# A second attention with its keys on the partitions

## The chip, the cores and the metric

The kernel runs on one core of one Trainium2 chip. The metric is device time in microseconds (us). Before the change three runs gave 1378.04, 1372.76 and 1374.49 us, a median of 1374.49 us. One further execution was profiled; its own time was 1377.02 us and the span of its trace is 1375.2 us.

## The reference, cut to what matters

The program is two transformer layers over x (4 x 256 tokens of 256 numbers): cross attention, a mixture of experts, a second cross attention, a second mixture of experts. The change touches only the second cross attention. It has 16 heads of 16 numbers and, unlike the first, treats the batch as one sequence: all 1024 queries see all 2048 keys. Its operands are rounded to 8 bits in the usual fake way:

```python
q = _fq_sym(q, axis=-1)          # per query and head: round(q/s)*s, s = max|q|/127
k = _fq_sym(k, axis=-1)          # per key and head
v = _fq_sym(v, axis=2)           # per column, over all 2048 keys
attn = softmax(q @ k.T)          # (16 heads, 1024 queries, 2048 keys)
attn = _fq_unsigned(attn, axis=-1)   # round(255 * attn / max) per query
out = attn @ v                   # then the heads side by side, out @ Wp + bp
```

The largest weight of a query must be known before any of its weights can be rounded, so both kernels compute every score twice: once to find the maximum ("look"), once to take the exponential. The exponential is scaled so that the largest becomes 255; adding 1024 on the way to a 16-bit float rounds it to a whole number.

## The kernel before, in words

Each stage is a function that writes one instruction list per engine; the engines run their lists in order and meet only at semaphores, so the order in which a list is written is the order of the work. Stages end with a meeting of all engines.

`keys1_block` projects the keys and values of one batch at a time (four turns of a loop), rounds the keys on VectorE, splits the rounded keys into three bf16 parts whose sum is the fp32 key (the lines of `stage`, with a fourth part of zeros), and TensorE turns them so that `k_stack` holds, for each pair of heads, 64 partitions per head (4 parts of 16 numbers) by 2048 keys. `queries1_block` does the same for the queries, in two halves; here the parts are three equal copies of the rounded integers, and their scale stays apart in `q_scale`. TensorE's transposes wait for VectorE's `stage_done` / `staged`, and ScalarE copies each turned bank into the stack.

`attention1_block` puts queries on the partitions. Its unit is a half: one tile of 128 queries, one head, 1024 of the 2048 keys; 8 tiles x 32 halves = 256 halves, 32 unrolled inside a loop over the tiles. GpSimd copies the queries of a head into `queue`, whose other head's rows are zero, so that all 128 rows of the array are used. For each half: TensorE writes the look scores (2 matmuls of 512 columns, L1512) and VectorE reduces each 512 to its maximum (L1628); five halves later TensorE writes the scores again (L1502), ScalarE takes the exponential of 1024 with bias, scale and a running sum (L1606), GpSimd rounds it to f16 (L1586), TensorE turns it in 8 transposes (L1526) into one bank, ScalarE and VectorE in turn take that bank back to SBUF as bf16 without the 1024 (L1617, L1675), and TensorE multiplies with the values, 8 matmuls of 16 columns (L1518). At the third half of each tile VectorE finishes the tile before: divides by the sums, multiplies by the scale of the values (`finish`).

For comparison inside the same program: `attention0_block`, which isn't changed, already has its keys on the partitions. Its `weigh` (L557) is four fp32 matmuls that use 32 columns of the array each, one head beside the other, between matmuls that use all 128 columns.

Of the kernel before, what the change touches and what calls it, by code (L numbers as in the profile page):

```python
# [1213 lines left out]
def keys1_block(nc, sh, dram, sem):  # L1214
# [9 lines left out]
    with ExitStack() as ctx:  # L1224
# [8 lines left out]
        stage = sb("stage", [P, KH, 4, HD], BF16)  # L1233
# [6 lines left out]
        rstd, xn = sb("rstd", [P, NT]), sb("xn", [P, NT, D])  # L1240
# [6 lines left out]
        STEPS = 10  # L1247

        with nc.Block() as block:
# [23 lines left out]
            def _(pe):  # L1273
# [14 lines left out]
                with pe.Fori(0, BATCH) as b:  # L1288
# [3 lines left out]
                    for n in range(TB):  # L1292
                        pe.wait_ge(stacked, b * TB + n + 1)
                        for j in range(2 * KT):
                            hp, kt = 2 * n + j // KT, j % KT
                            at = kt * H + 2 * hp
                            last = pe.transpose(turn[n % 2][:, j * P:(j + 1) * P],
                                                stage[:, at:at + 2, :, :].rearrange("p h a d -> p (h a d)"),
                                                sh.ident_bf[:, :])
                        last.then_inc(turned, 1)  # L1300

            @block.scalar
            def _(act):
# [3 lines left out]
                with act.Fori(0, BATCH) as b:  # L1307
                    for n in range(TB):
                        act.wait_ge(turned, b * TB + n + 2)
                        act.activation(sh.k_stack[:, 2 * n:2 * n + 2, bass.ds(b * KEYS, KEYS)],  # L1310
# [4 lines left out]
            def _(dve):  # L1315
# [9 lines left out]
                dve.wait_ge(stage_set, 1)  # L1325
                dve.sem_inc(kv_read, KT)
                with dve.Fori(0, BATCH) as b:
# [14 lines left out]
                    dve.wait_ge(kv_read, KT + (b + 1) * KT)  # L1342
                    step(dve.tensor_reduce(scale[:, :], keys[:, :, :], AX.X, ALU.max, apply_absolute_value=True))
# [4 lines left out]
                    step(dve.tensor_tensor(scaled[:, :, :], scaled[:, :, :], over(scale), ALU.mult))  # L1348
                    dve.wait_ge(turned, b * TB + 1)
                    step(dve.tensor_copy(stage[:, :, 0, :], scaled[:, :, :]))  # L1350
                    step(dve.tensor_tensor(parts[:, :, :], scaled[:, :, :], stage[:, :, 0, :], ALU.subtract))
# [12 lines left out]
                vstep(dve.tensor_scalar(sh.v_int[:, :, :], values[:, :, :], MAGIC, -MAGIC, ALU.add, ALU.add))  # L1364


def queries1_block(nc, sh, sem):

    with ExitStack() as ctx:
# [10 lines left out]
        with nc.Block() as block:  # L1380
# [29 lines left out]
            def _(dve):  # L1410
# [8 lines left out]
                step(dve.memset(stage[:, :, 3, :], 0.0))  # L1419
                for half in range(2):  # L1420
# [10 lines left out]
                    dve.sem_inc(staged, 1)  # L1431
                step(dve.tensor_scalar(sh.q_scale_neg[:, :, 0], sh.q_scale[:, :, 0], -1.0, None, ALU.mult))


def attention1_block(nc, sh, sem):
# [8 lines left out]

    HK = NK * P // 2  # L1450
    KH = NK // 2
    HALVES = 2 * H
    LOOK, SCORE = 5, 2
    CHUNKS = HK // 512
    SLOTS = 4
    with ExitStack() as ctx:
        def sb(n, shape, dt=F32):
            return ctx.enter_context(nc.sbuf_tensor(f"{n}_a1", shape, dt))

        exps = [sb(f"exps{i}", [P, HK]) for i in range(4)]  # L1460
        rounded = [sb(f"rounded{i}", [P, HK], F16) for i in range(4)]
        turned = [sb(f"turned{i}", [P, HK], BF16) for i in range(4)]
        most = sb("most", [P, 2, 2 * CHUNKS])
        top = sb("top", [P, 1])
        offset = sb("offset", [P, SLOTS, 1])
        sums = sb("sums", [P, 2, HALVES, 1])
        total, raw = sb("total", [P, H]), sb("raw", [P, H, HD])

        queue = sb("queue", [P, H, P], BF16)
        look = ctx.enter_context(nc.psum_tensor("look", [P, HK], F32))  # L1470
        score = [ctx.enter_context(nc.psum_tensor(f"score1_{i}", [P, HK], F32)) for i in range(2)]
        turn = ctx.enter_context(nc.psum_tensor("turn_a1", [P, HK], F16))
        out = ctx.enter_context(nc.psum_tensor("out_a1", [P, D], F32))
        look_done, most_done, offset_done = sem("look_done"), sem("most_done"), sem("offset_done")
        score_done, exp_done, round_done = sem("score_done_a1"), sem("exp_done_a1"), sem("round_done")
        turn_done, copy_done, pv_done = sem("turn_done"), sem("copy_done"), sem("pv_done_a1")
        tile_read, init, top_done, fin_step = sem("tile_read"), sem("init_a1"), sem("top_done"), sem("fin_step")

        queue_turn, queue_ready, queue_set = sem("queue_turn"), sem("queue_ready"), sem("queue_set")
        HB = 4  # L1480
        BLOCKS = H // HB

        def tile_of(t, n):

            return (t + n // HALVES) % NT if n >= HALVES else t

        with nc.Block() as block:  # L1490
            @block.tensor
            def _(pe):
                def product(bank, n, j):

                    h, c = n % HALVES // 2, n % 2
                    return pe.matmul(bank[:, j * 512:(j + 1) * 512], queue[:, h, :],  # L1496
                                     sh.k_stack[:, h // 2, c * HK + j * 512:c * HK + (j + 1) * 512],
                                     start=True, stop=True)

                def scores(n):  # L1500
                    for j in range(CHUNKS):
                        last = product(score[n % 2], n, j)  # L1502
                    last.then_inc(score_done, 1)

                def scores_to_reduce(t, n):
                    for j in range(CHUNKS):
                        if isinstance(t, int) and n == 0:
                            product(look, n, j).then_inc(look_done, 1)
                            continue
# [305 lines left out]
```

## Time and profile before

| | us |
|---|---|
| runs (median of 3) | 1374.49 |
| profiled execution, its own time | 1377.02 |
| span of its trace | 1375.2 |
| second attention's keys and values (533.0 to 627.4) | 94.4 |
| second attention's queries (627.4 to 650.2) | 22.8 |
| second attention itself (650.2 to 1158.7) | 508.5 |

All times within the trace are counted from the span's start. Over the whole span TensorE's matmuls are busy 80%, VectorE 70%, ScalarE 57%, GpSimd 37%. The second attention itself is over a third of the program; almost no data moves in it. A busy TensorE isn't a full one: matmuls overlap, and their ends are modelled, so it is the distance from one start to the next that is read as the price of a matmul in a row of such.

### The profile page before, as it was taken

Reading aid. Unit: us, or ns where it says so; the run is one execution under the profiler, and the core shown is the slowest. Engines: PE = TensorE matmul, PEld = TensorE weight load, DVE = VectorE, ACT = ScalarE, POOL = GpSimd, SP = SyncE. Lnnn points to the kernel's source line nnn. Section 1 sums busy time; section 2 is a strip of 40 time slices with the busy share of each in tenths; the row PEclk is TensorE's granted clock in tenths of the full one; section 3 lists DMA queues with packets and bytes.
Section 4 is the critical chain, followed back from the end, with each engine's and each line's share of the span. In section 5 each row is a group of like instructions: output and inputs, shape, how many; then the busy total and the mean of one; then the engine's idle time right before and its main releaser. Section 6 shows DMA issues by size and latency. Waiting matters only on the chain. (4 is left out here: it accounts for less than half of the span.)

```text
span 1375.2 us, 29895 instructions
## 1 busy us (share of the span) xinstructions
PE 1097.0 (80%) x9686; PEld 822.9 (60%) x9686; DVE 962.0 (70%) x1933; ACT 779.3 (57%) x1234; POOL 507.3 (37%) x533
## 2 busy tenths in 40 slices
PE   2899954599999984654798989889898988459993
PEld 1655543479999973543355555555555556348993
DVE  6122246358888737897688888899998987636874
ACT  1366621127777611122598989889898986113770
POOL 5266633400000031310365656566565653340004
PEclk7599985799999987875899999999999999569997
DMA  3666661317777520100000000000000000141883
GB/s 138 164 175 169 172 223 58 120 45 221 227 223 223 175 58 31 46 0 1 1 2 0 0 0 0 0 0 0 0 0 0 0 0 0 46 145 47 266 263 97
DMA packets 81978, 114.75 MB, mean 83 GB/s; under 512 B 9488, under 2 KB 52112, under 8 KB 81552
## 3 DMA queue, kind: packets, MB, share of 16 engines
q1 hardware_dynamic: 78144, 104.78, 25.7%
q0 software_dynamic: 3072, 8.39, 1.9%
q10 hardware_dynamic: 720, 1.06, 0.2%
q8 instruction: 22, 0.36, 0.1%
q14 instruction: 20, 0.16, 0.0%
HBM read 87.98 MB, written 26.21 MB: 83 GB/s over the span
## 5 line engine op out<-in xcount | busy, mean ns | idle before, releaser
L1628 DVE TENSOR_REDUCE most_a<-look 128x1 f32<-128x512 f32 x522 | 334.2, 680 | 8.8 <-PE look L1496 8.4
L1586 POOL TENSOR_SCALAR rounded_a<-exps_a 128x1024 f16<-128x1024 f32 x256 | 269.7, 1054 | 190.9 <-ACT exps_a L1606 162.0
L1606 ACT ACTIVATE exps_a<-score,offset_a,q_scale 128x1024 f32<-128x1024 f32 x258 | 307.7, 1201 | 3.1 <-PE score L1496 3.0
L1496 PE MATMUL look<-k_stack,queue_a 128*128 128x512 bf16 x522 | 183.8, 395 | 45.0 <-DVE most_a L1628 40.9
L1526 PEld LDWEIGHTS turn_a<-ident_half,rounded_a 128*128 128x128 f16 x2056 | 133.5, 99 | 88.0 <-issue 38.8
L1526 PE MATMUL turn_a<-ident_half,rounded_a 128*128 128x128 f16 x2056 | 159.5, 221 | 17.2 <-DVE turned_a L1675 12.1
L1617 ACT ACTIVATE turned_a<-turn_a 128x1024 bf16<-128x1024 f16 x128 | 131.0, 1023 | 56.8 <-PE turn_a L1526 56.8
L1496 PE MATMUL score<-k_stack,queue_a 128*128 128x512 bf16 x516 | 156.8, 386 | 0.0
L978 POOL DMA_INDIRECT xn_f<-expert_rows_out,place_f x16 | 15.5, 969 | 321.0 <-DMA expert_rows_out<-rows_out_f 316.7
L1675 DVE TENSOR_SCALAR turned_a<-turn_a 128x1024 bf16<-128x1024 f16 x128 | 88.3, 690 | 51.9 <-PE turn_a L1526 51.9
L1518 PEld LDWEIGHTS out_a<-v_int,turned_a 128*128 128x128 bf16 x2064 | 88.4, 97 | 48.6 <-issue 3.3
L1131 DVE TENSOR_TENSOR weights_lo_f<-weights_raw_f,weights_hi_f 128x768 fp32r<-128x768 f32 x113 | 108.2, 958 | 0.1
L1496 PEld LDWEIGHTS look<-k_stack,queue_a 128*128 128x128 bf16 x522 | 45.9, 98 | 99.4 <-DVE most_a L1628 81.2
L522 POOL TENSOR_SCALAR probs<-probs,exp_max_now,exp_min 128x1024 f32<-128x1024 f32 x64 | 78.0, 1226 | 70.7 <-ACT probs L650 70.6
L1081 ACT ACTIVATE weights_hi_f<-weights_raw_f 128x768 fp32r<-128x768 f32 x113 | 94.7, 838 | 0.0
L1148 DVE TENSOR_TENSOR hid_f<-silu_f,up_f 128x512 f32<-128x512 f32 x32 | 22.0, 687 | 98.8 <-ACT silu_f L1095 42.0
L1518 PE MATMUL out_a<-v_int,turned_a 128*128 128x16 bf16 x2064 | 89.1, 170 | 0.9 <-ACT turned_a L1620 0.9
L650 ACT ACTIVATE probs<-score 128x1024 f32<-128x1024 f32 x64 | 63.8, 1023 | 31.2 <-PE score L549 31.2
L229 PE MATMUL gate_f<-rows_hi_f,weights_hi_f 128*128 128x256 f32 x280 | 78.8, 282 | 2.3 <-DVE x L1161 2.3
L229 PE MATMUL gate_f<-rows_hi_f,weights_lo_f 128*128 128x256 f32 x280 | 79.0, 282 | 0.0
L229 PE MATMUL gate_f<-rows_lo_f,weights_hi_f 128*128 128x256 f32 x280 | 78.9, 282 | 0.0
L1023 PE MATMUL y_f<-weights_hi_f,hid_hi_f 128*128 128x256 f32 x218 | 63.7, 292 | 0.0
(297 smaller groups left out, 2605.9 us busy)
## 6 DMA issues: line engine op xcount, KB each, us to landing
weights_raw_f<-in_gu_f SPq DMA_DIRECT2D x125, 256.0 KB
weights_raw_f<-in_d_f SPq DMA_DIRECT2D x125, 128.0 KB
keys<-flat_k_halves SPq DMA_DIRECT2D x40, 256.0 KB, 4.8
rows_in_f<-expert_rows_in SPq DMA_DIRECT2D x34, 256.0 KB, 3.3
expert_rows_out<-rows_out_f SPq DMA_DIRECT2D x32, 256.0 KB, 3.2
flat_k_halves<-flat_k SPq DMA_DIRECT2D x20, 256.0 KB, 2.4
queries<-flat_q_halves SPq DMA_DIRECT2D x80, 64.0 KB, 2.5
expert_rows_in<-blank_o SPq DMA_DIRECT2D x1, 4608.0 KB, 14.9
```

The source lines that it names most:

```text
L229: last = pe.matmul(out, a, b, start=start and c == 0 and n == 0, stop=stop and c == C - 1 and n == 2, skip_group_check=not check)
L522: pool.tensor_scalar(probs[i][:, :, :], probs[i][:, :, :], exp_max_now[:, i:i + 1], sh.exp_min[:, 0:1], ALU.min, ALU.max).then_inc(clip_do ...
L1081: act.activation(hi[s][:, :], raw[s][:, :], ACT.Copy).then_inc(w_hi_done, 1)
L1131: dve.tensor_tensor(lo[s][:, :], raw[s][:, :], hi[s][:, :].bitcast(F32), ALU.subtract).then_inc(w_lo_done, 1)
L1496: return pe.matmul(bank[:, j * 512:(j + 1) * 512], queue[:, h, :], sh.k_stack[:, h // 2, c * HK + j * 512:c * HK + (j + 1) * 512], start=T ...
L1518: last = pe.matmul(out[:, h * HD:(h + 1) * HD], turned[n % 4][:, k * P:(k + 1) * P], sh.v_int[:, c * KH + k, h * HD:(h + 1) * HD], start=c ...
L1526: last = pe.transpose(turn[:, k * P:(k + 1) * P], rounded[n % 4][:, k * P:(k + 1) * P], sh.ident_half[:, :])
L1586: pool.tensor_scalar(rounded[n % 4][:, :], exps[n % 4][:, :], 1.0, SHIFT, ALU.mult, ALU.add).then_inc(round_done, 1)
L1606: act.activation(exps[n % 4][:, :], score[c][:, :], ACT.Exp, bias=offset[:, h % SLOTS, :], scale=sh.q_scale[:, tile_of(t, n) * H + h, :], ...
L1617: act.activation(turned[(n - 1) % 4][:, :], turn[:, :], ACT.Copy, bias=-SHIFT).then_inc(copy_done, 1)
L1628: dve.tensor_reduce(most[:, n // 2 % 2, at:at + 1], look[:, j * 512:(j + 1) * 512], AX.X, ALU.max).then_inc(most_done, 1)
L1675: dve.tensor_scalar(turned[(n - 1) % 4][:, :], turn[:, :], -SHIFT, None, ALU.add).then_inc(copy_done, 1)
```

## The change

The second attention is written anew with keys on the partitions. A group is one pair of heads and half of the queries (512); 16 groups. A step is 128 keys of a group; 16 steps to a group, 256 steps in all, written out without a loop.

- In a step TensorE multiplies the turned integer keys of one head (`ki_stack`, 64 rows of the array) with 512 queries (`q_now`), and the other head with the other 64 rows: 128 keys by 512 queries for each head, each head in one bank of its own. ScalarE takes the exponential, one instruction of 512 per head, scaled by the key's scale (per partition). The queries carry their scale and, in the fourth part, the shift that makes the largest weight 255, so no bias and no running sum are left in the exponential.
- GpSimd rounds both heads of a step at once (1024 wide, to f16), and there are no transposes of weights and no copies of them: the rounded weights are the moving operand of the second product, the values (32 columns per head: 16 numbers, 16 zeros) the stationary one. Every second step TensorE does this for two steps and two heads, 4 matmuls of 512 columns, each in 32 columns of the array, and another 4 with a tile of -1024, which take the 1024 out again.
- The sums are a product too: every other second step, `sum_col` (32 columns, one of them ones) with the fp32 exponentials, 4 fp32 matmuls of 512 columns in the four column groups.
- The look scores stay with queries on the partitions, 21 units ahead: one unit is 128 queries by 512 keys of both heads, and VectorE reduces both heads in one instruction of 1024. There are two look buffers of two banks, two score banks, two output banks.
- Once per group: GpSimd works out the shifts (6 small instructions), TensorE turns the group's queries (4 transposes), VectorE copies them to `q_now`; ScalarE copies the finished output bank, TensorE folds and turns it (4 fp32 matmuls), VectorE divides by the sums, GpSimd multiplies by the scale of the values.
- `keys1_block` also stages and turns the integer keys with the inverse scale in the fourth part: 8 instead of 4 rounds of 8 transposes and copies per batch, one more ScalarE instruction (3072 wide), five more small VectorE instructions, two more memsets at its start, and `v_int` has rows of 32 f16.
- `queries1_block` also keeps the scaled queries in three bf16 parts (`q_stage`): six more VectorE instructions per half.

The order on TensorE, from the diff:

```diff
+                for step in range(STEPS + 3):
+                    if step < STEPS:
+                        scores(step, 0)
+                    if step >= 3 and step % 2:
+                        sums(step - 3)
+                    if step < STEPS:
+                        scores(step, 1)
+                        if step + AHEAD < GROUPS * UNITS:
+                            look_scores(step + AHEAD)
+                    if step >= 4 and step % 2 == 0:
+                        weigh(step - 4)
+                    if step % CHUNKS == TURN_AT and step // CHUNKS + 1 < GROUPS:
+                        turn_queries(step // CHUNKS + 1)
+                    if step % CHUNKS == OUT_AT and step > CHUNKS:
+                        fold_out(step // CHUNKS - 1)
+                fold_out(GROUPS - 1)
```

and its parts:

```diff
+                def look_scores(n):
+                    (p, half), at = pair_half(n // UNITS), look_place(n)
+                    t, kc = half * HALF + n % UNITS // KT, n % KT
+                    if at >= 2:
+                        pe.wait_ge(look_read, at - 1)
+                    for h in range(2):
+                        rows = slice(64 * h, 64 * h + 64)
+                        last = pe.matmul(look[at % 2][:, h, :], sh.q_stack[rows, t * PAIRS + p, :],
+                                         sh.k_stack[rows, p, kc * 512:(kc + 1) * 512], start=True, stop=True)
+                    last.then_inc(look_done, 1)
...
+                def scores(step, h):
+                    group, c = step // CHUNKS, step % CHUNKS
+                    if step:
+                        pe.wait_ge(exp_done, 2 * step - 1 + h)
+                    if c == 0 and h == 0:
+                        pe.wait_ge(look_read, turn_place(group) + 1)
+                    rows = slice(64 * h, 64 * h + 64)
+                    pe.matmul(score[h][:, :], sh.ki_stack[rows, group % PAIRS, c * P:(c + 1) * P],
+                              q_now[group % 2][rows, :], start=True, stop=True).then_inc(score_done, 1)
+
+                def sums(first):
+                    group = first // CHUNKS
+                    pe.wait_ge(exp_done, 2 * first + 4)
+                    if first % CHUNKS == 0 and group >= 2:
+                        pe.wait_ge(out_taken, group - 1)
+                    for i in range(2):
+                        for h in range(2):
+                            rows = slice((2 * i + h) * ROW, (2 * i + h + 1) * ROW)
+                            last = pe.matmul(out[group % 2][rows, :], sum_col[:, :],
+                                             exps[(first + i) % EXPS][:, h, :],
+                                             start=first % CHUNKS == 0, stop=False, skip_group_check=True)
+                    last.then_inc(sums_done, 1)
+
+                def weigh(first):
+                    group, c = first // CHUNKS, first % CHUNKS
+                    pe.wait_ge(round_done, first + 2)
+                    for shifted in (True, False):
+                        for i in range(2):
+                            for h in range(2):
+                                rows = slice((2 * i + h) * ROW, (2 * i + h + 1) * ROW)
+                                last = pe.matmul(out[group % 2][rows, :], sh.v_int[:, c + i, 2 * (group % PAIRS) + h, :],
+                                                 rounded[(first + i) % ROUNDED][:, h, :] if shifted else back[:, :],
+                                                 start=False, stop=c == CHUNKS - 2 and not shifted, skip_group_check=True)
+                    last.then_inc(pv_done, 1)
```

In `keys1_block`, per batch, and in `queries1_block`, per half:

```diff
+                    act.wait_ge(ints_ready, b + 1)
+                    act.wait_ge(turned, b * 2 * TB + 1)
+                    act.activation(stage_int[:, :, 0:3, :], scaled[:, :, :].unsqueeze(2).to_broadcast([P, KH, 3, HD]),
+                                   ACT.Copy).then_inc(ints_staged, 1)
...
+                    step(dve.tensor_copy(stage_int[:, :, 3, 0:3], thrice(inverse)))
+                    step(dve.tensor_tensor(rest[:, :], inverse[:, :], stage_int[:, :, 3, 0], ALU.subtract))
+                    step(dve.tensor_copy(stage_int[:, :, 3, 3:6], thrice(rest)))
+                    step(dve.tensor_tensor(stage_int[:, :, 3, 6:9], thrice(rest), stage_int[:, :, 3, 3:6], ALU.subtract))
...
+                    now, parts = queries[:, own, :], sh.q_stage[:, own, :, :]
+                    step(dve.tensor_scalar(now, now, MAGIC, -MAGIC, ALU.add, ALU.add))
+                    step(dve.tensor_tensor(now, now, scale.unsqueeze(2).to_broadcast([P, TH // 2, HD]), ALU.mult))
+                    step(dve.tensor_copy(parts[:, :, 0, :], now))
+                    step(dve.tensor_tensor(now, now, parts[:, :, 0, :], ALU.subtract))
+                    step(dve.tensor_copy(parts[:, :, 1, :], now))
+                    step(dve.tensor_tensor(parts[:, :, 2, :], now, parts[:, :, 1, :], ALU.subtract))
```

## Rows read from the trace of the kernel before

**Rows 1.** Busy time by stage: us, then busy us and instructions per engine, granted clock.
```profile
533.00:627.40 94.40, 48.87 (x264) 38.60 (x264) 82.28 (x108) 19.18 (x22) 19.73 (x11) 0.75 0.09 28
627.40:650.20 22.80, 14.92 (x112) 13.46 (x112) 14.24 (x24) 7.75 (x8) 0.00 (x0) 0.65 0.00 1
650.20:1158.70 508.50, 444.88 (x5182) 269.43 (x5182) 444.24 (x959) 439.49 (x646) 299.91 (x329) 0.97 0.00 0
```

**Rows 2.** Costliest groups, attention: count, busy us, mean ns, idle before by releaser.
```profile
L1628 DVE TENSOR_REDUCE most_a<-look 128x1 f32<-128x512 f32 x522 | 334.2, 680 | 8.8 <-PE look L1496 8.4
L1586 POOL TENSOR_SCALAR rounded_a<-exps_a 128x1024 f16<-128x1024 f32 x256 | 269.7, 1054 | 190.9 <-ACT exps_a L1606 162.0
```

**Rows 3.** Timeline of two halves, TensorE: start us, length us, instruction, count.
```profile
723.64 0.39 PE L1496 MATMUL look<-k_stack,queue_a 128*128 128x512 bf16 x1 [0.33 <-DVE most_a L1628]
724.07 0.59 PE L1496 MATMUL score<-k_stack,queue_a 128*128 128x512 bf16 x2
724.50 0.61 PE L1526 MATMUL turn_a<-ident_half,rounded_a 128*128 128x128 f16 x8
727.27 0.39 PE L1496 MATMUL look<-k_stack,queue_a 128*128 128x512 bf16 x1 [0.33 <-DVE most_a L1628]
```

**Rows 4.** One line by itself: count, ns min/median/max, first and last start.
```profile
L1648 DVE COPY raw_a<-out_a x9: 411/412/415, 675.8 to 1157.2; 128x256 f32<-128x256 f32 x9
```

**Rows 5.** Timeline in the first attention: score, waiting exponential; fp32 weights in a row.
```profile
102.10 0.70 PE L549 MATMUL score<-queries,keys 128*128 128x512 f32 x2
102.84 1.02 ACT L650 ACTIVATE probs<-score 128x1024 f32<-128x1024 f32 x1 [0.37 <-PE score L549]
...
104.70 0.27 PE L229 MATMUL proj<-w_lo,ctx_hi 128*128 128x128 f32 x1
104.81 0.27 PE L229 MATMUL proj<-w_hi,ctx_lo 128*128 128x128 f32 x1
```

**Rows 6.** VectorE in the stretch of rows 3: the last two reduces before 727.27.
```profile
726.53 1.28 DVE L1628 TENSOR_REDUCE most_a<-look 128x1 f32<-128x512 f32 x2
```

**Rows 7.** More lines by themselves, columns as before.
```profile
L210 ACT ACTIVATE xt_hi<-kv x4: 597/597/597, 542.7 to 545.3; 128x512 fp32r<-128x512 f32 x4
L1343 DVE TENSOR_REDUCE scale_k<-keys_k x4: 1220/1220/1221, 555.5 to 600.1; 128x64 f32<-128x1024 f32 x4
L145 POOL CAST ident_bf<-ident x1: 289/289/289, 1.6 to 1.6; 128x128 bf16<-128x128 f32 x1
L1663 DVE MEMSET rounded_a<- x1: 912/912/912, 651.8 to 651.8; 128x1024 f16 x1
```

**Rows 8.** Timeline in the first attention around one L557 block, two windows.
```profile
101.01 0.40 PE L549 MATMUL score<-queries,keys 128*128 128x512 f32 x1
101.33 0.42 PE L557 MATMUL out<-probs,values 128*32 128x256 f32 x4
...
101.33 0.64 PE L557 MATMUL out<-probs,values 128*32 128x256 f32 x8
101.90 0.20 PEld L566 LDWEIGHTS proj<-ident,outs 128*128 128x128 f32 x2 [0.41 <-issue]
```

**Rows 9.** Timeline of the keys: one batch, then the start of the stage.
```profile
567.14 3.77 ACT L1310 ACTIVATE k_stack<-turn_k 128x1024 bf16 x4 [21.29 <-PE turn_k L1297]
574.84 0.69 DVE L1350 CAST stage_k<-scaled_k 128x1024 bf16<-128x1024 f32 x1
575.57 1.23 DVE L1351 TENSOR_TENSOR parts_k<-scaled_k,stage_k 128x1024 f32<-128x1024 f32 x1
578.28 3.24 DVE L1353 TENSOR_TENSOR stage_k<-parts_k,stage_k 128x1024 bf16<-128x1024 f32 x1
...
546.63 0.48 DVE L1324 MEMSET stage_k<- 128x512 uint32 x1
547.32 0.47 PE L229 MATMUL kv<-w_hi,ctx_hi_k 128*128 128x512 f32 x1 [2.10 <-DVEq L1326]
```

**Rows 10.** Timeline of the queries: VectorE's last instruction of the stage.
```profile
644.95 0.23 DVE L1432 TENSOR_SCALAR q_scale_neg<-q_scale 128x128 f32<-128x128 f32 x1 [0.16 <-DVE stage_q L1429]
```

More of the change, by code:

```diff
@@ L1469, in attention1_block @@
[L1469 to L1474, printed above, removed]
-        score_done, exp_done, round_done = sem("score_done_a1"), sem("exp_done_a1"), sem("round_done")
@@ L1476, in attention1_block @@
[L1476 to L1488, printed above, removed]
+        exps = [sb(f"exps{i}", [P, 2, QW]) for i in range(EXPS)]
@@ new lines, in attention1_block @@
+        rounded = [sb(f"rounded{i}", [P, 2, QW], F16) for i in range(ROUNDED)]
+        q_now = [sb(f"q_now{i}", [P, QW], BF16) for i in range(2)]
+        most = [sb(f"most{i}", [P, HALF, 2, UNITS // HALF]) for i in range(2)]
+        top, shift, rest = (sb(n, [P, HALF, 2]) for n in ("top", "shift", "rest"))
+        taken, recip, back = sb("taken", [P, QW]), sb("recip", [P, HALF, 2]), sb("back", [P, QW], F16)
+        sum_col, fold = sb("sum_col", [P, ROW]), sb("fold", [P, 2 * ROW])
+        look = [ctx.enter_context(nc.psum_tensor(f"look{i}", [P, 2, 512], F32)) for i in range(2)]
@@ L1492, in _ @@
             def _(pe):
[L1493 to L1503, printed above, removed]
@@ new lines, in turn_queries @@
+                def turn_queries(group):
+                    (p, half), at = pair_half(group), turn_place(group)
+                    pe.wait_ge(look_read, at - 1)
+                    pe.wait_ge(shift_set, 6 * group + 6)
+                    bank = look[at % 2][:, 0, 0:QW // 2].bitcast(BF16)
+                    for t in range(HALF):
+                        row = (half * HALF + t) * H + 2 * p
+                        last = pe.transpose(bank[:, t * P:(t + 1) * P],
+                                            sh.q_stage[:, row:row + 2, :, :].rearrange("p h a d -> p (h a d)"),
+                                            sh.ident_bf[:, :])
+                    last.then_inc(look_done, 1)
@@ new lines, in fold_out @@
+                def fold_out(group):
+                    at = out_place(group)
+                    pe.wait_ge(look_read, at - 1)
+                    pe.wait_ge(out_taken, group + 1)
+                    for t in range(HALF):
+                        last = pe.matmul(look[at % 2][:, 0, t * 2 * ROW:(t + 1) * 2 * ROW], taken[:, t * P:(t + 1) * P],
+                                         fold[:, :], start=t == 0, stop=True, skip_group_check=True)
+                    last.then_inc(look_done, 1)
```

358 lines of the change are left out of this document (178 added, 180 removed).

## The prediction

> **What bounds the kernel now.** I read the busy time by stage first, then the costliest groups, then the timeline of one stretch. The second attention takes 508.5 us at a granted clock of 0.97, nearly all of it at the higher level [rows 1]. TensorE, VectorE and ScalarE are each busy 439 to 445 us of it, GpSimd 300, so no single engine is full and the chain between them counts. The timeline repeats every 3.63 us (723.64 to 727.27) for two halves [rows 3]. The look matmul that opens the period waits for VectorE's reduce, and the costliest group of the stage is that reduce, 522 of 680 ns [rows 2, 3]. 128 pairs of halves by 3.63 make 465 us. The rest: a tile takes (1157.2 - 675.8) / 8 = 60.2 us [rows 4], where 16 pairs would take 58.1, and the stage needs 27 us more to start and end.
>
> The new kernel also has 256 steps, each with as many scores as a half. So the question is what two steps cost.
>
> **The prices.** A bf16 matmul of 512 columns: two of them start 0.43 us before what follows, so 0.215 each in a row, and one alone is recorded with 0.39 [rows 3]. From a matmul's end to ScalarE's start 0.04 (102.10 + 0.70, 102.84) [rows 5]. From VectorE's end to the matmul it releases 0.06 (726.53, then 0.60 between the two reduces and 0.68 for the second is 727.21) [rows 3, 6]; I use 0.05 for ScalarE's release too. An instruction of 512 on ScalarE 0.60 [rows 7], which I take for the exponential; the trace's exponentials of 1024 without a running sum are 1.02 [rows 5], so 0.5 to 0.65 bounds it.
>
> Four column groups: in the first attention the first four records of a block last 0.42 together and all eight 0.64 [rows 8], so the second four start 0.22 to 0.24 after the first. An fp32 matmul is two records, each of 256 columns; 0.42 for four is hardly more than one score matmul's 0.40 in the row above, so four heads cost what one does. For 512 columns I take twice the streaming, 0.45 a pass: 0.93 for a block of sums, with its staggered starts. The f16 block of 4 x 512 columns isn't in the trace: 0.215 if its loads are hidden, 0.24 if not (0.24 taken), 0.86 if the groups ran one after the other.
>
> The Trainium skill, TensorE: Matmul & The Clock Gate, section Measured speedup vs the span model, speaks against the full overlap: it gives 3.07 for four row tiles and 2.38 for three column tiles. By 4 / 3.07 each block of four would cost 1.3 times as much, 0.42 us more in two steps, some 54 us in all. By the 0.42 above the trace doesn't agree, so the sum goes by the row; the rule stays as a small rival.
>
> A change of the array's cut: the L557 block starts 0.32 after the last 512-column score, which streams 0.215, so 0.11 to go in, plus 0.02 for its first load; the next load waits until 0.57 after the block's start, 0.09 after its two passes [rows 8]. The new kernel changes between 64 rows and 32 columns, which the trace doesn't have. Bounds: nothing (if those two cuts can follow each other freely) to 0.25 (if both wait for the recorded end of 0.39). I take 0.13 in and 0.11 out, the row that it is nearest to.
>
> Two heads on 64 rows each: no such matmul in the trace. Between side by side (like the column groups, starts 0.01 apart) and one after the other (0.215), I take side by side, since the column groups do it. The Trainium skill, TensorEngine Tiling (Array Packing), section Theoretical Speedup, says up to twice for 64 rows; no run here shows it, and otherwise the sum is 27 us more.
>
> **Two steps of the new kernel,** in TensorE's written order from the odd step on:
> - scores of head 0: 0.215
> - change to columns 0.13, sums 0.93, change back 0.11
> - scores of head 1, then the wait: head 1's score bank is free for the next step only after its exponential: 0.39 + 0.04 + 0.60 + 0.05 = 1.08. Beside it run one look (0.43) and the next head 0 (0.215); 0.44 is idle
> - head 1 with the next look: 0.43
> - change 0.13, weigh 2 x 0.24 + 0.02 = 0.50, change 0.11
>
> Sum 3.64, against 3.63 for the same work before. The other engines are hidden: VectorE 2 x 1.22 by [rows 7] = 2.44, GpSimd 2 x 1.05 = 2.1 [rows 2], ScalarE 4 x 0.60 = 2.4. The reduces, the transposes and the copies of weights that go away are no longer what is late; in their place TensorE's queue is: the sums stand between the two heads' scores, the weigh behind the look, and all wait in order, so ScalarE waits for scores in every step. 128 x 3.64 = 466.
>
> Per group: the fold is 4 fp32 matmuls of two records, with fp32 weights of 128 columns 0.11 apart [rows 5], 0.88 and a change 0.13; the turn of the queries is 4 transposes, 0.3 at most (eight last 0.61 [rows 3]), 0.4 with its change; GpSimd's six small instructions (under 0.29 each by [rows 7]; 0.25 taken) lie ahead of it. Together 1.4, 16 times: 22. The shift itself starts three steps ahead, 5 us, and is hidden; if GpSimd lagged it would stop TensorE, up to 1.5 a group.
>
> Start: before the first exponential VectorE must reduce 16 units (1.13 apart: 0.60 for 512 in [rows 6], plus 0.53), then maximum 0.2, GpSimd's six 1.5 and their hand-overs 0.4, turn and take 0.7, three more units 3.4: 26 with the first score. End 2 to 3, given back by the last 21 steps without looks and the first without sums. Attention: 466 + 22 + 26 = 514, 5 us more than 508.5.
>
> **The keys.** At the start two more memsets stand before VectorE's release of the first projection, which begins right after the present one (546.63 + 0.48, then 547.32 [rows 9]): 0.48 and, for 4096 f16, 2.0 (as uint32, 4 x 0.48) to 3.7 (4 x 0.91 [rows 7]); 3.3 together. Per batch VectorE adds five small instructions of 0.2 to 0.35 (0.23 for 128 elements [rows 10]), 1.4: 5.6 in four batches. The eight rounds of transposes and copies (8 x 0.94, by four in 3.77 [rows 9]) end some 7 us after the staging, VectorE's next writing of `stage` comes 8.8 after it (574.84 against the batch's start near 566), so this wait costs nothing; if it did, 2 a batch. GpSimd's split moves some 3 us later and no longer meets the staging, which it stretches now (3.24 instead of 1.23 [rows 9]): 0 to -5; -1 taken. The wider `v_int` -0 to +2, nothing taken. +8, bounds +2 to +16.
>
> **The queries.** Six more VectorE instructions per half, 3 x 0.69 + 3 x 1.23 [rows 9] with hand-overs 6.0. The first six delay the second half: +6. The second six run beside the last transposes and copies, from 645.0 to 650.2 [rows 1, 10], and stick out by 1: +7.
>
> **Sum.** +5 + 8 + 7 = +20 on the profiled execution, 1377 to 1397. That execution is 2.5 above the median of the three runs, so 1395 for the median.
>
> **The rivals.**
> 1. The changes of the cut cost little (faster). Place: four changes in every two steps; price 0.48 x 128 = 61 us, and nothing else of the sum changes. For it: the trace has no change between rows and columns. Against: every change of cut that it has waits. From below 0.067 a change on average the kernel is faster by over 0.5%; at half price 1364, at none 1334.
> 2. The two 64-row heads run one after the other: +0.215 in two steps, 27 us: 1422. For it: nothing in the trace runs on 64 rows; against: column groups overlap.
> 3. The blocks of four overlap only in part (1449 by the page's factor), or the f16 blocks not at all: 2 x 0.64 in two steps, 1550. Against: [rows 8].
> 4. The stage runs at the lower clock level, as parts of the queries do (0.65, [rows 1]): every streaming term doubles, about 1.1 a step, 1670. Against: the attention now holds 0.97 with 445 busy us of 508, the new TensorE streams 2.7 of 3.64.
>
> **How the numbers follow.** A difference within 0.5% (7 us) is about what a measurement can't tell from none. The forecast (two steps at 3.5 to 3.8): 0.50, of which 0.11 lies within 0.5% and 0.39 slower. Rival 1: 0.32, of which 0.30 faster and 0.02 within. Rival 2: 0.12. Rivals 3 and 4: 0.06. So faster 0.30, the same 0.13, slower 0.57. The forecast's own range is 1377 to 1415 (0.15 us in two steps is 19). The range for 8 in 10, 1340 to 1440, takes in rival 1 but for changes at nearly nothing, and rival 2 with some delay on top.
>
> **What would show it.** In the changed kernel: two steps 3.64 apart; ScalarE idle for scores, about 1.2 of 3.64; the four sums' records within 0.03 of each other and the second four 0.45 later; looks of two heads within 0.02; a gap of 0.1 after each block; the first exponential 26 us into the attention; the keys 102 and the queries 30 us long. It is wrong if the two heads' records start 0.2 apart (rival 2), if score follows weigh without a gap (rival 1), or if VectorE or GpSimd, not TensorE's order, is what the scores wait for.

## The result, and the profile after

The changed kernel takes 1391.3 us (four runs, 1388.49 to 1398.0) against 1374.1 us of the kernel before: 1.0127 times as long, 95% interval 1.0086 to 1.0169. The whole interval lies above 1, so the kernel is slower, by 0.9 to 1.7%. The forecast was 1395, slower. The profiled execution has a span of 1389.1 us, 13.9 more than before.

Where this went is read from the busy time by stage. For the changed kernel, keys, queries and attention, columns as in [rows 1]:

```profile
539.50:643.30 103.80, 58.78 (x392) 45.89 (x392) 89.04 (x130) 44.74 (x42) 19.87 (x11) 0.80 0.08 25
643.30:673.60 30.30, 14.68 (x112) 13.31 (x112) 26.67 (x37) 7.76 (x8) 0.00 (x0) 0.66 0.00 1
673.60:1181.00 507.40, 417.25 (x3264) 97.62 (x3264) 321.45 (x320) 334.27 (x529) 296.69 (x372) 0.97 0.00 1
```

The keys are 9.4 us longer, the queries 7.5, the attention is 1.1 shorter: +15.8. The stages around them, which nobody touched, also differ between the two executions: the part ahead of the keys takes 539.5 us instead of 533.0, the part behind the attention 207.6 instead of 215.9. In the profiles of this study these two parts vary from 531 to 540 and from 205.5 to 216, whatever the kernel, so they are scatter and not the change's.

In the attention three engines lost work: TensorE went from 5182 matmuls to 3264, VectorE from 444 to 321 busy us, ScalarE from 439 to 334; GpSimd kept its own (297 of 300). The stage is hardly shorter for that. The costliest groups say why (count, busy us, mean ns, then idle time before them and its releaser):

```profile
L1692 ACT ACTIVATE exps_a<-score,k_scale 128x512 f32<-128x512 f32 x512 | 326.8, 686 | 142.1 <-PE score L1572 141.7
L1707 DVE TENSOR_REDUCE most_a<-look 128x2 f32<-128x1024 f32 x256 | 305.0, 1225 | 137.9 <-PE look L1538 137.7
L1572 PE MATMUL score<-q_now_a,ki_stack 64*128 64x512 bf16 x512 | 175.7, 388 | 74.4 <-ACT exps_a L1692 74.2
```

ScalarE waits 142 us for scores and VectorE 138 for looks; before, the reduces waited 8.8 [rows 2]. TensorE itself waits 74 us for exponentials (third line). This is the timeline of two steps on TensorE (compare [rows 3]):

```profile
806.75 0.39 PE L1572 MATMUL score<-q_now_a,ki_stack 64*128 64x512 bf16 x1
807.07 1.07 PE L1584 MATMUL out<-exps_a,sum_col_a 128*32 128x512 f32 x8
808.07 0.39 PE L1572 MATMUL score<-q_now_a,ki_stack 64*128 64x512 bf16 x1
808.07 0.60 PE L1538 MATMUL look<-k_stack,q_stack 64*128 64x512 bf16 x2
808.30 0.38 PE L1572 MATMUL score<-q_now_a,ki_stack 64*128 64x512 bf16 x1
809.24 0.39 PE L1572 MATMUL score<-q_now_a,ki_stack 64*128 64x512 bf16 x1 [0.56 <-ACT exps_a L1692]
809.24 0.60 PE L1538 MATMUL look<-k_stack,q_stack 64*128 64x512 bf16 x2
809.77 0.40 PE L1597 MATMUL out<-rounded_a,v_int 128*32 128x512 f16 x4
809.99 0.39 PE L1597 MATMUL out<-back_a,v_int 128*32 128x512 f16 x4
810.32 0.39 PE L1572 MATMUL score<-q_now_a,ki_stack 64*128 64x512 bf16 x1
```

and on ScalarE:

```profile
806.10 0.69 ACT L1692 ACTIVATE exps_a<-score,k_scale 128x512 f32<-128x512 f32 x1
807.26 0.69 ACT L1692 ACTIVATE exps_a<-score,k_scale 128x512 f32<-128x512 f32 x1 [0.47 <-PE score L1572]
808.49 1.85 ACT L1692 ACTIVATE exps_a<-score,k_scale 128x512 f32<-128x512 f32 x3 [0.55 <-PE score L1572]
```

Two steps are 3.57 us (806.75 to 810.32). Read the first fence from the top: head 0's score, then the sums for a whole microsecond, and only then head 1's score, although its bank has been free since 806.10 + 0.69; ScalarE, done with head 0 at 807.95, stands idle until 808.49. At 809.24 it is the other way round: head 1's score waits 0.56 for an exponential, with nothing beside it.

### The profile page after: what moved, and what is told of

It reads as the page before. It is cut to its first block and busy times, and to the rows that moved or that the text cites. A ratio compares the mean times of both kernels' runs of the same rounds, so it can differ in the third digit from the quotient of the medians.

```text
span 1389.1 us, 23168 instructions
## 1 busy us (share of the span) xinstructions
PE 1076.4 (77%) x7896; PEld 654.7 (47%) x7896; DVE 862.3 (62%) x1329; ACT 699.6 (50%) x1137; POOL 505.5 (36%) x576
## 3 DMA queue, kind: packets, MB, share of 16 engines
q0 software_dynamic: 3072, 8.39, 1.8%
## 5 line engine op out<-in xcount | busy, mean ns | idle before, releaser
L1692 ACT ACTIVATE exps_a<-score,k_scale 128x512 f32<-128x512 f32 x512 | 326.8, 686 | 142.1 <-PE score L1572 141.7
L1707 DVE TENSOR_REDUCE most_a<-look 128x2 f32<-128x1024 f32 x256 | 305.0, 1225 | 137.9 <-PE look L1538 137.7
L1572 PE MATMUL score<-q_now_a,ki_stack 64*128 64x512 bf16 x512 | 175.7, 388 | 74.4 <-ACT exps_a L1692 74.2
L1572 PEld LDWEIGHTS score<-q_now_a,ki_stack 64*128 64x128 bf16 x512 | 38.3, 93 | 287.8 <-ACT exps_a L1692 249.3
L1538 PE MATMUL look<-k_stack,q_stack 64*128 64x512 bf16 x512 | 154.2, 402 | 12.4 <-DVE most_a L1707 9.5
L1584 PE MATMUL out<-exps_a,sum_col_a 128*32 128x512 f32 x1024 | 137.3, 608 | 0.2 <-ACT exps_a L1692 0.2
L1023 PE MATMUL y_f<-weights_hi_f,hid_lo_f 128*128 128x256 f32 x218 | 61.2, 281 | 0.0
L1023 PE MATMUL y_f<-weights_lo_f,hid_hi_f 128*128 128x256 f32 x218 | 61.1, 280 | 0.0
L549 PE MATMUL score<-queries,keys 128*128 128x512 f32 x130 | 49.4, 464 | 9.6 <-DMA keys<-flat_k_halves 5.9
L229 PEld LDWEIGHTS gate_f<-rows_hi_f,weights_hi_f 128*128 128x128 f32 x280 | 53.0, 189 | 2.7 <-issue 2.7
```

The lines of the kernel that those rows point to most:

```text
L229: last = pe.matmul(out, a, b, start=start and c == 0 and n == 0, stop=stop and c == C - 1 and n == 2, skip_group_check=not check)
L1023: last = pe.matmul(bank[:, j * D:(j + 1) * D], third(a, l)[:, j * P:(j + 1) * P], b[s], start=k == 0 and m == 0 and j == 0, stop=k == K - ...
L1538: last = pe.matmul(look[at % 2][:, h, :], sh.q_stack[rows, t * PAIRS + p, :], sh.k_stack[rows, p, kc * 512:(kc + 1) * 512], start=True, st ...
L1572: pe.matmul(score[h][:, :], sh.ki_stack[rows, group % PAIRS, c * P:(c + 1) * P], q_now[group % 2][rows, :], start=True, stop=True).then_in ...
L1584: last = pe.matmul(out[group % 2][rows, :], sum_col[:, :], exps[(first + i) % EXPS][:, h, :], start=first % CHUNKS == 0, stop=False, skip_ ...
L1692: act.activation(exps[step % EXPS][:, h, :], score[h][:, :], ACT.Exp, scale=sh.k_scale[:, c, 2 * (group % PAIRS) + h:2 * (group % PAIRS) + ...
```

## The experiments

Ratios are against the kernel before, run on the same chip; the changed kernel's is 1.0127. A difference to the changed kernel is taken from two such ratios, so it carries both intervals, 7 to 12 us; the lengths of two steps, read from the traces, don't carry them.

**1. The staging alone.** The changed keys and queries stages with the attention of before (two more of its small tiles are laid into others, left out here):

```diff
-def attention1_block ...            # of the changed kernel
+def attention1_block ...            # of the kernel before, with
+        turned = [sb(f"turned{i}", [P, HK], F16) for i in range(4)]
+                                         sh.v_int[:, c * KH + k, h, 0:HD],
```

> The changed kernel's keys and queries stages with the second attention of before (its turned weights in f16, its value operand taken from the wider v_int, two of its small tiles laid into tiles that it doesn't use). Theory: the whole difference comes from the staging. Keys are 9.4 us and queries 7.5 us longer in the changed kernel's trace, the attention 1.1 shorter: 1374 + 17 = 1391, keys about 104 and queries about 30 us long here too. Rival: the staging hides, and the difference sits in the attention or in the stages around it (which differ by +6 and -8 us between the two profiled executions): 1380 or less.

Ratio 1.0135 (1.009 to 1.0181), as the changed kernel's. By stage:

```profile
530.70:631.50 100.80, 58.10 (x392) 45.02 (x392) 86.39 (x130) 44.65 (x42) 20.09 (x11) 0.79 0.07 26
631.50:662.70 31.20, 15.48 (x112) 14.01 (x112) 26.68 (x37) 7.76 (x8) 0.00 (x0) 0.66 0.00 1
662.70:1172.60 509.90, 445.67 (x5182) 269.66 (x5182) 444.35 (x959) 439.64 (x646) 299.88 (x329) 0.97 0.00 0
```

The keys are 6.4 and the queries 8.4 us longer than in [rows 1], the old attention is what it was (509.9 against 508.5). So the slowdown is the staging, and the new attention neither gains nor loses beyond a us or two.

**2. The sums behind head 1's score.** Same work, same four changes of the array's cut:

```diff
                         scores(step, 0)
-                    if step >= 3 and step % 2:
-                        sums(step - 3)
                     if step < STEPS:
                         scores(step, 1)
                         ... look_scores(step + AHEAD)
+                    if step >= 3 and step % 2:
+                        sums(step - 3)
```

> The changed kernel with the block of sums moved behind head 1's scores and the look of the odd step; the same work and the same four changes of the array's cut. Theory (TensorE's written order makes the scores late): from head 1's score to the next one 3.2 to 3.3 us instead of 3.56, so 34 to 46 us less: 1345 to 1357. Rival 1 (the blocks and the changes of the cut cost what they cost, wherever they stand): no change, 1391. Rival 2 (VectorE's or GpSimd's work paces the steps): no change, 1391.

1346.8 us, ratio 0.9845 (0.9803 to 0.9887): faster than both kernels. Its two steps on TensorE:

```profile
843.41 0.39 PE L1572 MATMUL score<-q_now_a,ki_stack 64*128 64x512 bf16 x1 [0.19 <-ACT exps_a L1692]
843.41 0.60 PE L1538 MATMUL look<-k_stack,q_stack 64*128 64x512 bf16 x2
843.94 1.06 PE L1584 MATMUL out<-exps_a,sum_col_a 128*32 128x512 f32 x8
...
846.76 0.39 PE L1572 MATMUL score<-q_now_a,ki_stack 64*128 64x512 bf16 x1 [0.19 <-ACT exps_a L1692]
```

3.35 instead of 3.57, a little more than expected. Both rivals (the block costs the same wherever it stands; VectorE or GpSimd paces) fall. The move is worth 38 us (0.0282 of 1367.9). In the trace the stretch from the first exponential to the last is 42 us shorter (431.6 instead of 473.8): some 27 by the steps (128 x 0.21), and the rest at the ends of the groups, where fold and turn now add some 0.3 us each time instead of 1.4.

**3. One block with fewer changes of cut.** The sums right behind the weigh of the even step, two changes in two steps instead of four:

```diff
-                    if step >= 3 and step % 2:
-                        sums(step - 3)
                     ...
                     if step >= 4 and step % 2 == 0:
                         weigh(step - 4)
+                    if step >= 2 and step % 2 == 0 and step - 2 < STEPS:
+                        sums(step - 2)
```

> The changed kernel with the sums put right behind the weigh of the even step: two changes of the array's cut in two steps instead of four, otherwise the same work. Theory (order): the long block of 0.45 + 0.91 us now stands once between two scores, and the step behind it needs two exponentials one after the other: 1.98 + 0.43 + 0.585 + 0.687 + 0.05 = 3.73 instead of 3.56, 22 us more: 1413. Rival 1 (the changes of the cut are what costs): two changes fewer, 0.19 less in two steps, 24 us less: 1367.

1417.5 us, ratio 1.036 (1.0321 to 1.04), slower than the changed kernel by some 32 us, where 22 were expected:

```profile
842.88 0.39 PE L1572 MATMUL score<-q_now_a,ki_stack 64*128 64x512 bf16 x1 [0.19 <-ACT exps_a L1692]
...
843.64 0.39 PE L1597 MATMUL out<-back_a,v_int 128*32 128x512 f16 x4
843.86 1.03 PE L1584 MATMUL out<-exps_a,sum_col_a 128*32 128x512 f32 x8
844.82 0.39 PE L1572 MATMUL score<-q_now_a,ki_stack 64*128 64x512 bf16 x2
...
846.07 0.39 PE L1572 MATMUL score<-q_now_a,ki_stack 64*128 64x512 bf16 x1 [0.64 <-ACT exps_a L1692]
846.65 0.39 PE L1572 MATMUL score<-q_now_a,ki_stack 64*128 64x512 bf16 x1 [0.19 <-ACT exps_a L1692]
```

The sums follow the weigh's second pass by 0.22, so no change is paid there. Yet two steps are 3.77 (842.88 to 846.65; 3.73 expected): the scores behind the long block come together, and the next two wait 0.64 and 0.19 for their exponentials. Fewer changes, worse order, slower.

**4. Both heads on one half of the rows,** in the looks and in the scores (head 1's operands are left out: it is computed from head 0's, the exponential's scale included):

```diff
-                        rows = slice(64 * h, 64 * h + 64)
+                        rows = slice(0, 64)
```

> The changed kernel with both heads' scores and looks on rows 0 to 63 of the array (so head 1 is computed from head 0's operands). Theory: at present a score of head 1 and a look, or the look's second half and a score of head 0, run side by side on the two halves of the rows; on the same rows one follows the other, and the even step's look delays the weigh by 0.215: 128 x 0.215 = 28 us more, 1419. The records of a pair then start 0.2 apart instead of 0.003. Rival: the two halves of the rows don't really overlap now: no change, 1391.

Ratio 1.0412 (1.0365 to 1.0459). Score, the look's two halves and the next score now start one behind the other, some 0.22 apart (847.05, 847.28, ..., 847.71); in the changed kernel they start in pairs, one of each pair on either half of the rows (808.07, then 808.30):

```profile
844.67 0.59 PE L1538 MATMUL look<-k_stack,q_stack 64*128 64x512 bf16 x2
...
847.05 0.39 PE L1572 MATMUL score<-q_now_a,ki_stack 64*128 64x512 bf16 x1
847.28 0.59 PE L1538 MATMUL look<-k_stack,q_stack 64*128 64x512 bf16 x2
847.71 0.90 PE L1572 MATMUL score<-q_now_a,ki_stack 64*128 64x512 bf16 x2
848.45 0.38 PE L1538 MATMUL look<-k_stack,q_stack 64*128 64x512 bf16 x1
```

Two steps are 3.78 (844.67 to 848.45), 0.21 more: the halves of the rows do overlap in the changed kernel, at the price the prediction gave to its absence. The time rose by more (39 us against 27 from the steps); some 8 us of the rest lie in the first group, 38.8 us long where the others take 31.6 (in the changed kernel 28.8 and 29.9). There the granted clock stays low: 0.50 from 695 to 710 and 0.65 from there to 725, in the changed kernel 0.56 and then 1.00. Why it stays low longer is not shown.

**5. The look between the two scores,** in the odd steps, with the sums behind:

```diff
                         scores(step, 0)
+                        if step % 2 and step + AHEAD < GROUPS * UNITS:
+                            look_scores(step + AHEAD)
                         scores(step, 1)
-                        if step + AHEAD < GROUPS * UNITS:
+                        if step % 2 == 0 and step + AHEAD < GROUPS * UNITS:
                             look_scores(step + AHEAD)
```

> The kernel with the sums behind head 1's scores, and in the odd steps the look also moved, between the scores of head 0 and head 1 (where TensorE waits for head 1's exponential anyway). Same work, same four changes of cut. Theory (order): in sums_later the odd step's look delays the sums by 0.23 behind head 1's score; between the scores it stands in a wait: two steps 3.1 instead of 3.36, 33 us less than sums_later, some 70 us less than the changed kernel: about 1318. Rival: the two halves of the rows then overlap less (a look no longer beside a score), which gives back 0.22 a pair: no gain over sums_later, 1350.

1324.3 us, ratio 0.9678 (0.9621 to 0.9736). On TensorE, from a score to the one two steps later:

```profile
854.14 0.39 PE L1572 MATMUL score<-q_now_a,ki_stack 64*128 64x512 bf16 x2
...
857.28 0.39 PE L1572 MATMUL score<-q_now_a,ki_stack 64*128 64x512 bf16 x2
```

Two steps are 3.14, close to the expected 3.1. By the ratios 61 us of the expected 70 arrived against the changed kernel, and the rival (less overlap, no gain over experiment 2) falls.

**6. The sums in f16,** in the changed kernel's own order:

```diff
-        exps = [sb(f"exps{i}", [P, 2, QW]) for i in range(EXPS)]
+        exps = [sb(f"exps{i}", [P, 2, QW], F16) for i in range(EXPS)]
-        sum_col, fold = sb("sum_col", [P, ROW]), ...
+        sum_col, fold = sb("sum_col", [P, ROW], F16), ...
```

> The changed kernel, in its own order, with the exponentials and the ones of the sums in f16: a sum is then one pass over 512 columns (0.225) instead of two of 0.455. Theory: the sums stand on the path with their full length: 3.56 - 0.68 = 2.88 for two steps, 128 x 0.68 = 87 us less: 1304. Rival 1: what counts is the two changes of cut around the sums, not their length: a few us less, 1380 or more. Rival 2: VectorE or GpSimd is next behind: no less than 2.45 and 2.2 us in two steps by their own instructions, so it would not show.

1316.1 us, ratio 0.962 (0.9539 to 0.97):

```profile
854.87 0.39 PE L1572 MATMUL score<-q_now_a,ki_stack 64*128 64x512 bf16 x1
...
857.13 0.39 PE L1572 MATMUL score<-q_now_a,ki_stack 64*128 64x512 bf16 x1
857.45 0.40 PE L1584 MATMUL out<-exps_a,sum_col_a 128*32 128x512 f16 x4
857.78 0.39 PE L1572 MATMUL score<-q_now_a,ki_stack 64*128 64x512 bf16 x1
```

The score behind the sums now starts 0.33 after them instead of 1.00, and two steps are 2.91 (854.87 to 857.78): the sums stood on the path with their full length. The exponentials (687 ns) and the rounding (1044 ns) take as long as before, so no other engine's work explains it. In the time 69 us of the expected 87 arrived (0.0507 of 1364.8). Some 10 are missing at the end: the last 16 steps take 33.2 us from the first exponential to the last, the groups before 24.0. There the granted clock falls, to 0.58 and in the 15 us after that to 0.50:

```profile
1045.00:1060.00 15.00, 13.83 (x104) 3.99 (x103) 10.99 (x12) 12.38 (x22) 10.45 (x11) 1.00 0.00 1
1060.00:1075.00 15.00, 13.40 (x72) 2.90 (x68) 0.42 (x1) 10.49 (x18) 9.75 (x15) 0.58 0.00 1
```

**7. Both together:** f16 sums behind, and the look between the scores in every step.

> The sums in f16 and behind head 1's scores, and in every step the look between the scores of head 0 and head 1. Theory: two steps then need 2 x (score, look, score, change, block, change) with the waits for the exponentials beside them; 2.6 to 2.7, where ScalarE's four exponentials, 0.585 apart, would be 2.34 and VectorE's two reduces 2.34: 110 to 120 us less than the changed kernel: about 1275. Rival: f16 exponentials or f16 rounding on GpSimd take longer than fp32 and become the bound: over 3 in two steps, 1320 or more.

1283.9 us, ratio 0.9382 (0.9328 to 0.9436). It ran again beside experiment 9:

> look_between_f16 again, beside the version with idle matmuls on the same chip: 0.938 of the kernel before, as measured, two steps at 2.69.

0.9431 (0.9401 to 0.9461). On TensorE, in that second run:

```profile
847.88 0.39 PE L1572 MATMUL score<-q_now_a,ki_stack 64*128 64x512 bf16 x1
847.89 0.59 PE L1538 MATMUL look<-k_stack,q_stack 64*128 64x512 bf16 x2
848.46 0.39 PE L1572 MATMUL score<-q_now_a,ki_stack 64*128 64x512 bf16 x1
...
850.57 0.39 PE L1572 MATMUL score<-q_now_a,ki_stack 64*128 64x512 bf16 x1
```

Two steps are 2.69 (847.88 to 850.57), as expected; of the 110 to 120 us expected against the changed kernel 102 and 95 arrived by the two ratios. ScalarE is now nearly full:

```profile
L1691 ACT ACTIVATE exps_a<-score,k_scale 128x512 f16<-128x512 f32 x512 | 322.2, 685 | 47.1 <-PE score L1572 27.8 <-POOL rounded_a L1671 18.9
```

47 us idle ahead of its exponentials instead of 142. This kernel is 6% faster than the kernel before and 7% faster than the changed one.

**8. One scale for all exponentials** (`scale=0.000001`; the scale of each key is left out):

> The changed kernel with one constant as the scale of all exponentials instead of one per key on the partitions (so the weights are wrong). Which part of the exponential's 0.687 us is this scale? If it costs the difference to the 0.60 of a copy of 512: exponentials at 0.60, two steps 3.47, 11 us less. If not: 0.687 as before and no change; then it is the price of an exponential of 512, and my 0.60 was the wrong row.

One run, 1380.4 us, 1.011 times the kernel before on its chip; a single run can't tell 11 us. The trace can. The line by itself, count, then ns min/median/max, first and last start, for this kernel:

```profile
L1692 ACT ACTIVATE exps_a<-score x512: 591/597/617, 695.4 to 1157.4; 128x512 f32<-128x512 f32 x171
```

and for the changed kernel:

```profile
L1692 ACT ACTIVATE exps_a<-score,k_scale x512: 678/687/698, 701.7 to 1175.5; 128x512 f32<-128x512 f32 x171
```

The scale from the partitions costs 0.09 of the 0.687, and the stretch from first to last exponential shrinks from 473.8 to 462.0 us: 0.09 in two steps, not four times that, as it must be if one exponential in two steps stands on the path.

**9. Idle matmuls at the end,** two of 512 columns on half the rows in each step without a look:

```diff
                         if step + AHEAD < GROUPS * UNITS:
                             look_scores(step + AHEAD)
+                        else:
+                            fill(step)
```

> sums_f16 with two idle matmuls of 512 columns on rows 0 to 63 in each of the last 21 steps (into an output bank that is free just then; none in the five steps in which none is), where no looks are left. In sums_f16 the granted clock falls from 1.00 to 0.50 some 20 us after the last look, and the last 16 steps, first exponential to last, take 34.2 us where the groups before take 24.6. Theory (the clock follows what TensorE has to do): with the idle matmuls the clock stays at 1.00 and the last 16 steps take 23 to 25 us. Rival (the drop has another cause): 0.50 and about 34 us again.

For experiment 6 they did what the theory said (the second of the stretches above):

```profile
1060.00:1075.00 15.00, 14.04 (x105) 3.38 (x102) 3.01 (x4) 12.68 (x21) 12.35 (x18) 1.00 0.01 1
```

The last 16 steps, first exponential to last, took 23.4 us instead of 33.2. (Two readings in the expectation are wrong: 34.2 is 33.2, and the clock fell 6 us after the last look, at 1062.5, not some 20.) The time, 1317.5 us in one run, is 0.963 of the kernel before against 0.962 without the idle matmuls: one run can't show a gain of 10 us.

> The same idle matmuls in look_between_f16, whose last 16 steps take 26.8 us instead of 22.5. Theory: the clock stays at 1.00 at the end, 4 us less in the attention, 0.3% of the time, which the comparison can barely tell. Rival: the idle matmuls stand in front of the scores and cost what they give back.

For experiment 7 they failed: ratio 0.9428 (0.94 to 0.9457) beside 0.9431 without them, and the clock fell all the same, to 0.74 here and to 0.50 in the 14 us behind. The last 16 steps took 30.0 us, longer than the 27.1 without them:

```profile
1050.00:1065.00 15.00, 13.92 (x88) 4.68 (x86) 0.50 (x2) 11.43 (x19) 9.94 (x10) 0.74 0.01 2
```

The fall comes at 1057.2, within the five steps that have no idle matmuls (1053.9 to 1063.8); but in experiment 6 the clock held through the same five. Whether they let it fall is open; no run fills them.

## Why the prediction was right, point by point

- **The direction and the place.** Three stages were forecast at +8, +7 and +5; they are +9.4, +7.5 and -1.1, together 15.8 instead of 20. Experiment 1 shows the first two by themselves (+6.4 and +8.4).
- **Two steps, 3.64 forecast, 3.57 measured.** Term by term from the timeline: score and change to columns 0.32 (forecast 0.345), sums and change back 1.00 (1.04), the wait for head 1's exponential 1.17 (1.08), head 1, look and change 0.53 (0.56), weigh and change 0.55 (0.61). The mechanism is as written: TensorE's order, with the sums in front of one score and the weigh in front of another. Experiments 2, 3, 5 and 6 show it by position alone and by length alone.
- **Two terms were off and covered each other.** The exponential is 0.687, not 0.60: I took a copy of 512 without a scale from the partitions [rows 7] for its price, and experiment 8 gives the 0.09 to that scale. The Trainium skill, ScalarE: Activation LUTs, section What ACT_TABLE_LOAD costs, says that each such operand adds some 93 ns; the trace agrees (687 against 597 ns). The forecast left it out. On the other side a change of the cut costs about 0.10 in either direction, where I had 0.13 and 0.11: a block starts 0.32 behind a score that streams 0.22, the score 0.33 behind a pass that streams 0.22. Each f16 pass is 0.22 apart from the next (809.77, 809.99), not 0.24.
- **Groups and ends.** From the first exponential to the last 473.8 us pass, of which 128 x 3.56 are 456; the remaining 18 stand against 22 for fold and turn. The first exponential comes 28.1 us into the attention instead of 26 (the items of that sum add only to 24.3); of the difference 1.28 is a load of ScalarE's table in front of it, which the sum did not have. From the last exponential's start to the stage's end 5.5 us pass, where 2 to 3 were to be given back. Steps -10, groups -4, start +2 and end +5.5 make the attention 507.4 instead of 514.
- **The keys.** At the start two memsets were forecast at 3.3 together. They are 0.48 and 1.76, with 0.38 between:

```profile
553.51 0.48 DVE L1333 MEMSET stage_int_k<- 128x512 uint32 x1
554.38 1.76 DVE L1334 MEMSET v_int<- 128x2048 uint32 x1 [0.38 <-issue]
...
572.50 0.32 DVE L1368 CAST stage_int_k<-inverse_k 128x192 bf16<-128x192 f32 x1
...
573.53 0.57 DVE L1371 TENSOR_TENSOR stage_int_k<-rest_k,stage_int_k 128x192 bf16<-128x192 f32 x1
```

  The four small instructions take 1.64 us of a batch (572.50 to 574.14), where 1.4 stood for all five; the last is 0.57 long. With the fifth and the hand-overs the last batch is 2.1 longer (611.34 to 625.77, before 597.34 to 609.69), so four batches cost some 8.3 and not 5.6. Some 2 of that come back, not 1: beside GpSimd's split the last instruction of the staging took 3.24 instead of 1.23 in two batches before, and now in one (1.94 in another). In experiment 1, the same staging, it took 1.23, 1.94, 1.23 and 1.23, and the keys were 3.0 us shorter: this meeting of the two engines is what tells the 9.4 from the 6.4. The eight rounds of transposes delayed nothing, as forecast: VectorE never waits for them.
- **The queries.** The first six instructions push the second half back by 5.97 us (654.25 to 660.22), the second six end at 673.0, and the stage is 7.5 longer: as forecast.
- **Rival 1** (changes of the cut cost little) did not come: they cost about 0.40 instead of 0.48 in two steps, and the point from which it would have decided, 0.067 a change, was not reached. Experiment 3 shows that saving two of them does not pay when the order gets worse.
- **Rival 2** did not come: score and look start together at 808.07, and experiment 4 puts its price at 0.21 in two steps, as worked out. One sign did not come as written: the looks of the two heads start not within 0.02 but 0.22 apart in most steps, each beside a score of the other head; the price is the same. **Rival 3** did not come either: four matmuls side by side take 0.22 to the next pass, as long as one of 512 columns takes (847.05 to 847.28 in experiment 4), a factor close to 4. The Trainium skill, TensorE: Matmul & The Clock Gate, section Measured speedup vs the span model, gives 3.07 for four row tiles; carried over to these column groups it does not hold. **Rival 4** did not come: the stage keeps 0.97.
- **Slips in the working.** The 0.06 from VectorE's end to the matmul is right, but it is read behind the first of the two reduces (726.53 + 0.68 = 727.21); the 0.60 doesn't belong to that sum. Rival 3's second price makes 1395 + 128 x 1.28 = 1559, not 1550. Neither touches the forecast.

What is owed to luck: the two errors inside the two-step sum, +0.09 for the exponential and some -0.16 for changes and passes, and the scatter of the untouched stages, which is as large as half the effect.

## What to carry to other kernels

When a change takes work off the engines and the time stays, look at the order in which one engine's queue is written: here moving one block by a single place was worth 38 us, more than the saved instructions had brought. Price a wait chain with the very form of the instruction that is in it; an operand that comes from the partitions is part of the form. Preparation for a cheaper inner loop can fall to the engine that already sets its stage, as it did here to VectorE, and is then paid in full.

## What the runs showed of the hardware

- With 32 columns to a group, an f16 block of four 512-column matmuls is 0.22 us, as one matmul of 512 columns; in fp32 the same block is two passes, the second 0.45 behind the first (807.07, 807.52), four times as much (0.33 against 1.00 from the block's start to the next score, changes included). The second pass of the sums in the changed kernel:

```profile
807.52 0.61 PE L1584 MATMUL out<-exps_a,sum_col_a 128*32 128x512 f32 x4
```

- An exponential of 512 on ScalarE takes 0.687 us with a scale per partition, 0.597 with a constant, both into f32; into f16 it is 0.687 with the scale as well.
- A kernel with less for TensorE to do at the end can be granted half the clock there: in experiment 6 1.00 until 1062.5, 6 us behind the last look, and 0.50 from there to the stage's end at 1106; in the changed kernel 1.00 to the end. All kernels of this study with the new attention and fp32 sums kept 1.00 there, the faster ones of experiments 2 and 5 too, but for 7 us in experiment 3; both kernels with f16 sums fell. That the longer fp32 sums hold it up fits this, but no run tests it alone. Idle matmuls held it at 1.00 once and not the other time.
